# Residual placed in PSUM by ScalarE, square roots on ScalarE, and a split last store in the tail of a graph network kernel

## The diff under test

ScalarE copies y into PSUM (`place_y`, `late_place`, `last_place`) ahead of the product with w, for the last four pairs, and the product accumulates onto it; `residual2` for pairs LAST-3 and LAST-2, the ScalarE copy and GpSimd addition for LAST-3, and `add_y` go. Statistics and normalising of those pairs read PSUM. Pair LAST-1 has a float32 product (`late_project`) of two float32 matmuls a graph, where it had the split one of six a graph. The aggregation of each of the last two graphs has one PSUM bank and one copy out. The roots of the last pair's variances are ScalarE's Sqrt with a reciprocal on VectorE; a first small Sqrt (`sqrt_table`) stands in step LAST-1. The last graph is normalised in two halves of 128 features, which are stored by the SP queue and the ACT queue.

```diff
-        last_agg = [[ps_y[:, 0, 0:P], ps_h[:, 0, 0:P]], [ps_v[:, 0, 0:P], ps_v[:, 1, 0:P]]]
-        last_out = [ps_agg[:, LAST % 2, 0:D], ps_out[:, 0]]
+        last_agg = [place.rearrange("p (c i) -> p c i", c=C) for place in (ps_v[:, 1, 0:D], ps_agg[:, (LAST - 1) % 2, 0:D])]
+        late_out = [ps_h[:, 0], ps_y[:, 0, 0:D]]
+        last_out = [ps_agg[:, LAST % 2, 0:D], ps_v[:, 0, 0:D]]
         def out_place(k):
-            if k in (LAST - 1, LAST - 3, LAST - 5):
+            if k in (LAST - 3, LAST - 5):
                 return ps_y[:, 1].rearrange("p (b d) -> p b d", b=PER)
...
             sp.wait_ge(late_half_out_ready, 1)
             sp.dma_start(out[LAST - 1, :, 0:D], out_sb[(LAST - 1) % 3][:, 0]).then_inc(last_stored, DMA)
-            for b in range(PER):
-                sp.wait_ge(last_out_ready, b + 1)
-                sp.dma_start(out[LAST, :, b * D:(b + 1) * D], last_out_sb[:, b]).then_inc(last_stored, DMA)
+            sp.wait_ge(last_out_ready, 1)
+            sp.dma_start(out[LAST, :, 0:D], last_out_sb[:, 0]).then_inc(last_stored, DMA)
+            sp.wait_ge(last_out_ready, 2)
+            sp.dma_start(out[LAST, :, D:D + P], last_out_sb[:, 1, 0:P]).then_inc(last_stored, DMA)
...
-            def late_normalise_from_psum():
+            def late_normalise_from_psum(b):
                 k = LAST - 1
-                act.wait_ge(late_offset_ready, 1)
-                act.wait_ge(stored[k % 3], loads(k - 3, 3))
-                for b in range(PER):
-                    act.activation(out_sb[k % 3][:, b], out_place(k)[:, b], ACT.Identity, bias=late_offset[:, b:b + 1],
-                                   scale=late_rstd[:, b:b + 1]).then_inc(late_half_out_ready, 1)
-            def late_sum_of(k):
-                act.wait_ge(out_done, k + 1)
-                act.activation(late_sum[:], out_place(k), ACT.Copy).then_inc(late_sum_ready, 1)
-            def last_aggregate(b, c):
-                act.wait_ge(last_agg_done, C * b + c + 1)
-                act.activation(last_agg_sb[:, b, c], last_agg[b][c], ACT.Copy).then_inc(last_agg_ready, 1)
+                if b == 0:
+                    act.wait_ge(late_offset_ready, 1)
+                    act.wait_ge(stored[k % 3], loads(k - 3, 3))
+                act.activation(out_sb[k % 3][:, b], late_out[b], ACT.Identity, bias=late_offset[:, b:b + 1],
+                               scale=late_rstd[:, b:b + 1]).then_inc(late_half_out_ready, 1)
+            def place_y(k):
+                act.wait_ge(y_ready, k + 1)
+                act.wait_ge(res2_ready, k - 1)
+                act.activation(out_place(k), y[k % 3][:], ACT.Copy).then_inc(y_placed, 1)
+            def late_place(b):
+                k = LAST - 1
+                act.wait_ge(y_ready, k + 1)
+                act.wait_ge(res1_ready, k + 1)
+                act.activation(late_out[b], y[k % 3][:, b], ACT.Copy).then_inc(late_placed, 1)
+            def sqrt_table():
+                act.activation(last_std1[:, 0:1], epsilon[:, 0:1], ACT.Sqrt)
+            def last_std1_of(b):
+                act.wait_ge(last_moments1_ready, b + 1)
+                act.activation(last_std1[:, b:b + 1], last_moments1[:, b, 1:2], ACT.Sqrt,
+                               bias=epsilon[:, 0:1]).then_inc(last_std1_ready, 1)
+            def last_std2_of(b):
+                act.wait_ge(last_moments2_ready, b + 1)
+                act.activation(last_std2[:, b:b + 1], last_moments2[:, b, 1:2], ACT.Sqrt,
+                               bias=epsilon[:, 0:1]).then_inc(last_std2_ready, 1)
+            def late_aggregate():
+                act.wait_ge(agg_done, LAST)
+                act.activation(late_agg_sb[:], agg(LAST - 1), ACT.Copy).then_inc(late_agg_ready, 1)
+            def last_place(b):
+                act.wait_ge(last_y_ready, b + 1)
+                if b == 0:
+                    act.wait_ge(agg_lo_ready, LAST - 1)
+                else:
+                    act.wait_ge(last_res1_ready, PER)
+                act.activation(last_out[b], y[LAST % 3][:, b], ACT.Copy).then_inc(last_placed, 1)
+            def last_aggregate(b):
+                act.wait_ge(last_agg_done, b + 1)
+                act.activation(last_agg_sb[:, b], last_agg[b], ACT.Copy).then_inc(last_agg_ready, 1)
...
                     normalise1(k - 1)
+                    if k > LAST - 3:
+                        place_y(k - 1)
                 elif there(k + 2):
                     leaky_of(k + 2)
                     exponentials(k + 2)
                 if not late:
                     v1_hi(k + 1)
                 if k == LAST - 1:
-                    late_normalise2(LAST - 4)
+                    sqrt_table()
                 aggregate_hi(k - 1)
                 if k == LAST - 1:
-                    late_sum_of(LAST - 3)
+                    late_normalise2(LAST - 4)
...
-            for k in range(PAIRS):
+            for k in range(LAST):
                 step(k)
-            for b in range(PER):
-                for c in range(C):
-                    last_aggregate(b, c)
+            normalise1(LAST - 1)
+            last_std1_of(0)
+            late_place(0)
+            late_place(1)
+            last_std1_of(1)
+            late_aggregate()
+            last_place(0)
+            last_aggregate(0)
+            last_aggregate(1)
+            last_place(1)
             late_normalise2(LAST - 3)
             late_normalise2(LAST - 2)
-            late_normalise_from_psum()
+            last_std2_of(0)
+            late_normalise_from_psum(0)
+            last_std2_of(1)
+            late_normalise_from_psum(1)
             act.wait_ge(late_half_out_ready, 2)
             act.dma_start(out[LAST - 1, :, D:2 * D], out_sb[(LAST - 1) % 3][:, 1]).then_inc(last_stored, DMA)
+            act.wait_ge(last_out_ready, 3)
+            act.dma_start(out[LAST, :, D + P:2 * D], last_out_sb[:, 1, P:D]).then_inc(last_stored, DMA)
...
+            def late_statistics(b):
+                dve.wait_ge(*((late_half_done, 1) if b == 0 else (out_done, LAST - 2)))
+                dve.bn_stats(late_stats[:, b], out_place(LAST - 3)[:, b]).then_inc(late_stats_ready, 1)
+            def late_moments():
+                dve.wait_ge(late_stats_ready, PER)
+                for b in range(PER):
+                    last = dve.bn_aggr(moments2[(LAST - 3) % 3][:, b], late_stats[:, b])
+                last.then_inc(moments2_ready, 1)
...
+                dve.wait_ge(last_std1_ready, b + 1)
+                dve.reciprocal(last_rstd1[:, b:b + 1], last_std1[:, b:b + 1]).then_inc(last_rstd1_ready, 1)
                 dve.wait_ge(last_rstd1_ready, b + 1)
                 if b == 0:
-                    dve.wait_ge(late_res2_ready, 1)
+                    dve.wait_ge(y_placed, 1)
...
+                dve.wait_ge(last_std2_ready, b + 1)
+                dve.reciprocal(last_rstd2[:, b:b + 1], last_std2[:, b:b + 1]).then_inc(last_rstd2_ready, 1)
+                dve.wait_ge(last_rstd2_ready, b + 1)
+                for part in [slice(0, D)] if b == 0 else [slice(0, P), slice(P, D)]:
+                    dve.tensor_scalar(last_out_sb[:, b, part], last_out[b][:, part],
+                                      last_moments2[:, b, 0:1], last_rstd2[:, b:b + 1],
+                                      ALU.subtract, ALU.mult).then_inc(last_out_ready, 1)
...
                         moments2_of(k - 3)
+                    if k == LAST - 1:
+                        late_statistics(0)
...
-            statistics2(LAST - 3)
             last_normalise1(1)
-            moments2_of(LAST - 3)
-            aggregate_lo(LAST - 1)
-            residual2(LAST - 2)
+            late_statistics(1)
+            late_moments()
             statistics2(LAST - 2)
             moments2_of(LAST - 2)
             statistics2(LAST - 1)
...
-            late_residual2()
-            last_norm1(0)
-            last_norm1(1)
             norm2(LAST - 3)
             norm2(LAST - 2)
-            last_rstds()
+            late_rstds()
...
+            def late_project():
+                pe.wait_ge(late_agg_ready, 1)
+                for b in range(PER):
+                    pe.wait_ge(late_placed, b + 1)
+                    for c in range(C):
+                        last = pe.matmul(late_out[b], late_agg_sb[:, c, b], w_sb[:, c], start=False,
+                                         stop=c == C - 1, skip_group_check=True)
+                    last.then_inc(late_out_done, 1)
...
-            def add_y(k, b):
-                if k == LAST - 1 and b == 0:
-                    pe.wait_ge(late_sum_ready, 1)
-                if b == 0 or k == LAST:
-                    pe.wait_ge(*((y_ready, k + 1) if k < LAST else (last_y_ready, b + 1)))
-                pe.matmul(out_place(k)[:, b] if k < LAST else last_out[b], identity[:], y[k % 3][:, b],
-                          start=b == 0 or k == LAST, stop=False, skip_group_check=True)
...
```

(107 more changed lines are left out.)

## The program it belongs to

```python
# 64 graphs, 128 nodes, 256 features, all float32
e = leaky_relu(sj[:, None, :] + si[:, :, None] + ab[0], 0.2)     # sj, si: projections of x @ Wv + bv
t = adj * exp(e); t = t / (sum(t, -1) + 1e-12)
H = relu(x @ Wk[0] + t @ x @ Wk[1] + t @ t @ x @ Wk[2] + sum of biases)
y = layernorm(x + H)                       # over the 256 features, eps 1e-5
out = layernorm(y + (adj @ y) @ w)
```

## The kernel as it stood

| | before |
|---|---|
| median of 3 runs | 274.03 us (273.63 to 274.36) |
| the profiled execution | 274.78 us, span 273.0 us |
| TensorE matmul busy | 267.5 us (98%) |
| VectorE busy | 217.7 us (80%) |
| ScalarE busy | 187.8 us (69%) |
| GpSimd busy | 194.0 us (71%) |
| chain that ended last, by engine | PE 95%, DMA, POOL, ACT and DVE 1% each |
| granted TensorE clock | 1.0 |

### Its profile

One profiled execution on the slowest core, in us unless ns is written; L12 is line 12 of the kernel. 1 busy time (PEld: TensorE's weight loads), 2 busy tenths in 40 slices (PEclk: granted clock), 3 DMA queues, 4 the chain that ended last, 5 costly groups with the idle time before them and its releaser, 6 DMA issues.

```text
span 273.0 us, 6042 instructions
## 1 busy us (share of the span) xinstructions
PE 267.5 (98%) x1899; PEld 248.0 (91%) x1899; DVE 217.7 (80%) x615; ACT 187.8 (69%) x428; POOL 194.0 (71%) x419
## 2 busy tenths in 40 slices
PE   8999999999999999999999999999999999999993
PEld 3899999999999999999999999999999999999992
DVE  0677788888898888889888888988888898788895
ACT  2688677776667777666777766677776667765653
POOL 2567547788777778877777887777788777557564
PEclk9999999999999999999999999999999999999999
DMA  7958256757793487545774485943893458622204
GB/s 210 302 163 134 32 128 148 124 90 148 150 150 129 97 110 142 164 142 155 117 76 141 153 155 136 151 130 98 103 160 99 117 115 100 128 68 77 95 25 154
DMA packets 28758, 34.91 MB, mean 128 GB/s; under 512 B 7091, under 2 KB 16694, under 8 KB 28726
## 3 DMA queue, kind: packets, MB, share of 16 engines
q1 hardware_dynamic: 28016, 34.12, 58.4%
q10 hardware_dynamic: 710, 0.40, 0.5%
HBM read 26.09 MB, written 8.42 MB: 126 GB/s over the span
## 4 chain that ended last, share of the span: by engine, by line
PE 95%; DMA 1%; POOL 1%; ACT 1%; DVE 1%; issue 0%; POOLq 0%; DVEq 0%; ACTq 0%
PE ps_v L1077 30%; PE ps_y L1077 16%; PE ps_out L1077 14%; PE ps_h L1077 11%; PE ps_agg L1250 10%; PE ps_v L1187 3%; PE ps_v L1191 3%; PE ps_v L1189 3%; PE ps_agg L1077 2%; DMA WY_sb<-Wk_dram 1%; PE ps_y L1105 1%; PE ps_v L1105 1%; PE ps_y L1234 0%; PE ps_out L1169 0%; PE ps_out L1273 0%
## 5 line engine op out<-in xcount | busy, mean ns | idle before, releaser
L1077 PE MATMUL ps_v<-WX_hi,XT_hi 128*128 128x512 f32 (+1 forms) x128 | 47.7, 373 | 0.1
L1077 PE MATMUL ps_v<-WX_lo,XT_hi 128*128 128x512 f32 (+1 forms) x128 | 47.4, 371 | 0.0
L1077 PE MATMUL ps_v<-WX_hi,XT_lo 128*128 128x512 f32 (+1 forms) x128 | 47.4, 370 | 0.0
L978 POOL TENSOR_TENSOR XT_lo<-xt,XT_hi 128x512 fp32r<-128x512 f32 x32 | 41.3, 1290 | 5.4 <-DVE WX_lo L895 2.7
L990 POOL TENSOR_TENSOR alpha<-exps,adjs 128x256 f32<-128x256 f32 x31 | 22.9, 738 | 30.3 <-ACT exps L466 30.0
L994 POOL TENSOR_TENSOR alpha_lo<-alpha,alpha_hi 128x256 fp32r<-128x256 f32 x31 | 22.8, 736 | 18.4 <-ACT alpha_hi L475 18.4
L1077 PE MATMUL ps_y<-WY_hi,XT_hi 128*128 128x258 f32 x112 | 34.1, 305 | 0.0
L1250 PEld LDWEIGHTS ps_agg<-adjs,y 128*128 128x128 f32 x248 | 32.0, 191 | 2.2
L498 ACT ACTIVATE y<-res,offset,rstd 128x256 f32<-128x256 f32 x62 | 33.6, 591 | 0.4 <-POOL offset L949 0.4
L491 ACT ACTIVATE V_hi<-ps_v 128x512 fp32r<-128x512 f32 x32 | 19.1, 597 | 20.3 <-PE ps_v L1077 20.1
L1250 PE MATMUL ps_agg<-adjs,y 128*128 128x128 f32 x248 | 32.6, 274 | 0.0
(11 more groups left out here) (168 smaller groups left out, 850.6 us busy)
## 6 DMA issues: line engine op xcount, KB each, us to landing
xt<-xt_dram SPq DMA_DIRECT2D x32, 256.0 KB, 5.7
nodes<-nodes_dram SPq DMA_DIRECT2D x32, 256.0 KB, 5.9
out_dram<-out_sb SPq DMA_DIRECT2D x30, 256.0 KB, 5.5
adjs<-adjs_dram SPq DMA_DIRECT2D x32, 128.0 KB, 5.8
spread<-si_rows_dram SPq DMA_DIRECT2D x29, 128.0 KB, 4.8
W_sb<-Wk_dram SPq DMA_DIRECT2D x2, 256.0 KB, 3.9
si_rows_dram<-scores SPq DMA_DIRECT2D x29, 1.0 KB, 4.0
WY_sb<-Wk_dram ACTq DMA_DIRECT2D x1, 256.0 KB, 4.1
```

What stands on the lines that cost most here:

```text
L978: pool.tensor_tensor(XT_lo[k % 7][:].rearrange("p c b i -> p (c b i)"), xt_sb[k % 4][:], XT_hi[k % 7][:].rearrange("p c b i -> p (c b i)") ...
L1077: last = pe.matmul(to, a, b, start=start and n == 0, stop=stop and n == 2, skip_group_check=True)
```

## Timing with the edit

Run time stayed within half a per cent, down by 0.21%.

The changed kernel took 273.36 us (median of 17 runs, 272.98 to 274.04) where the kernel before took 273.93 us (17 runs, 273.59 to 274.63): 0.57 us less, a ratio of 0.9979 with a 95% interval of 0.9972 to 0.9985. The predicted median was 273.0 us. The fall is 0.21%: inside the band of 0.3%, to which the prediction gave 0.32, and not beyond it, to which it gave 0.61. Each set of times has the kernel before timed beside it, and the sets are from several chips, so two variants are best compared by what each gains on its own kernel before.

What follows compares the result with a forecast made beforehand. TensorE was taken to set the pace up to the last hop, then the last graph's statistics and roots. 1.2 - 0.5 + 0.2 gave 0.9 to 1.0 us off 274.03 us: 273.0 us, between 272.3 and 273.9 us.

Steps and rivals of the forecast that it cites:

- TensorE's share: At the kernel's end on TensorE: 1.72 us of additions go, 0.30 us comes back; done 1.4 us sooner, 1.2 us after waits.
- hold the second root of the last pair back: On ScalarE, normalisations waiting for GpSimd's offsets stand ahead; the second root comes 0.5 us later than the statistics would allow.
- The exchange of the power on GpSimd for a root with a reciprocal: In the last pair's roots: the power took about 0.58 us of 1.16 us; the root with a reciprocal costs about the same.
- the last store: At the end: two half normalisations take little more than 0.54 us; early first half and smaller last store return about 0.2 us.
- The Sqrt's table: On ScalarE: table changes back and forth delay copies TensorE needs, end near 275.5 us; slower by over 0.3% got 0.07.

## Looking back

### Why the prediction was right in kind and too large in size

The time fell by 0.57 us, from 273.93 to 273.36 us. The cause is that TensorE has less to do in the last dozen microseconds. With four identity products of 0.43 us each put back where the additions of y stood, and all else as changed, the kernel took 274.37 us, 1.0 us above the changed kernel and 0.33 us above the kernel before, timed beside it.

- TensorE's share was predicted at 1.4 us and 1.2 us after waits. Measured from a mark, the first product of pair LAST-2 with w, to the last statistics, the end went from 8.24 to 6.94 us, 1.30 us. The terms were right as well: 1.72 us of additions gone, and the product of pair LAST-1 at 1.73 us in place of 1.42 us.
- ScalarE was predicted to hold the second root of the last pair back by 0.5 us. The root started 0.65 us behind its moments, as half a normalisation of pair LAST-1 ran in between, and that had waited until 267.38 us for an offset from GpSimd. With the root ahead of the normalisation, in a kernel that also had the last graph whole, VectorE ended 0.41 us sooner, and not 0.65 us, as its own normalisation of the graph before then stood ahead of the reciprocal. From the moments to the last normalisation it was 1.16 us in the change and 0.73 us with the root ahead, so the hold cost 0.43 us.
- The exchange of the power on GpSimd for a root with a reciprocal was taken as even. It left out that the addition of epsilon on VectorE (0.21 us) goes too. From the moments to the last normalisation it was 0.92 us before and 0.73 us with the root ahead, so the exchange is worth 0.19 us once ScalarE's order is out of the way. In the order of the change it was worth nothing: the same roots back on GpSimd gave 273.39 us against 273.36 us.
- The step that failed is the last store. The prediction had the first half leave early and the smaller last transfer give back 0.2 us. Nothing came back. The two half normalisations took 0.73 us in place of 0.54 us, and the smaller store was not quicker: 64 KB took 1.9 to 2.0 us from issue to landing, and 128 KB 1.9 us. From VectorE's end to the end of the span it was 2.38 us in the change and 2.33 us before, so the step cost 0.24 us in place of giving back 0.2 us. With the last graph whole and in one store the kernel took 273.17 us, 0.2 us less, and its end in the profile was 0.07 us shorter. Why 64 KB and 128 KB took the same, no run separates.
- The Sqrt's table, named as the strongest way to a slower kernel, near 275.5 us, a figure given without a working, cost nothing that shows: one load of 1.28 us, over 0.43 us before ScalarE took up its next input, and none behind it.

In the terms of the prediction the profiles give -1.30 (TensorE) + 0.43 (the hold) - 0.19 (the exchange) + 0.24 (the split store) = -0.82 us, where the end, from the mark to the end of the span, is 0.83 us shorter (0.73 to 0.83 us over two profiles of each kernel) and 0.9 to 1.0 us was predicted. That this comes close is in part luck: the store's term was off by 0.44 us, and the other three were each off the other way, by 0.36 us together.

The median fell by less than that, 0.21%, where the prediction held more than 0.3% the likeliest. The change timed again beside the kernel before was 0.53 us faster, with an interval of 0.33 to 0.90 us, and the kernel before timed against itself was 0.16 us off. By the profiles the changed kernel loses 0.06 to 0.10 us between the first few products and the mark, by an instruction that the runs do not single out. The remaining 0.1 to 0.2 us is open. Of the distance to the predicted 273.0 us another 0.1 us is the starting point: the prediction counted from 274.03 us, three runs of the kernel before, and 17 runs have 273.93 us.

### What to carry to other kernels

When the chain runs over one engine until the end, work taken off it there is worth its length only until another path is late: 1.30 us less on TensorE shortened the end by 0.83 us, as the chain then ran over GpSimd's offset for pair LAST-1 and the normalisation on ScalarE that waited for it. A value that the last output waits for should stand ahead of other outputs' work on its engine, above all where that work waits for a third engine. A split of the last store pays only if the smaller store lands sooner by more than the second operation ahead of it costs; here the two smaller operations cost 0.19 us more and the landing was no shorter. Two profiled spans are to be lined up at a mark before they are compared: here 0.67 us of 1.5 us had nothing to do with the change.

### What the runs showed of the hardware

- The first four float32 matmul instructions after the warm-up took 2.00 us in one profile and 1.10 us in another of the same kernel (the second four took 0.97 us in both), with a granted clock of 1.00 in the records of both. The first product of pair LAST-2 with w started 0.78 us apart in the two, which is the size of the whole gain. Over eight profiles of these kernels the first four took 1.10 to 2.00 us. The Trainium skill, "TensorE: Matmul & The Clock Gate", section "What's actually happening", says that the number of slow matmuls at a kernel's start varies from run to run. That may bear on the spread here; the granted clock of these records does not show it.
- A normalisation of 128x256 took 0.54 us on VectorE and two of 128x128 took 0.73 us together; a Sqrt of 128x1 took 0.28 to 0.30 us on ScalarE, and a reciprocal of 128x1 0.13 to 0.16 us on VectorE.
- In the last 4 us a queue was busy for 0.33 to 0.46 us with the issue of one store. In the kernel with the second root ahead of the normalisations, data that was ready at 268.89 us went out at 269.12 us behind the store before it.
- In the changed kernel the last stores of 64 KB landed 1.9 and 2.0 us behind their issue, and the stores of 128 KB 1.7 to 2.0 us.
